# Edge embedding of the last 14 full groups as three products of rounded halves

## Chip, cores and metric

The kernel runs on one core of one Trainium2 chip. The time is device microseconds of a whole execution; its median over 3 runs is given. A profile records one further execution, instruction by instruction.

## The reference

One layer of a graph network over 3125 nodes of width 256, with 50,000 edges whose attributes have width 128, all in float32. The part that matters here:

```
xn  = layernorm(x)
e   = edge_attr @ W_edge + b_edge            # 50000x128 @ 128x256
msg = relu(xn[src] + e)
agg = segment_sum(msg, dst)                  # dst is sorted
h   = relu(((1+eps)*xn + agg) @ W1 + b1) @ W2 + b2, then a batch norm and a relu
x   = x + h + linear_attention(xn)
x   = x + mixture_of_8_experts(layernorm(x)) # two experts per node
```

## The kernel before, in words

Edges are taken in 66 groups: 65 full ones of 6 tiles of 128 edges and a tail of 80 edges. Every engine has its own instruction stream and walks the groups n = 0 to 65 in order; semaphores (counters that one engine raises and another waits on) tie them together. The order on each engine is written out by hand.

For group n the work is:
- SP (SyncE) loads the attributes (`load_edges`, L434) two groups ahead, into one of two buffers.
- PE (TensorE) turns the six 128x128 tiles with six transposes into PSUM banks 0 and 1 (`transpose_edges`, L444; the view of both banks is `eaT_out`). ACT (ScalarE) copies all 768 columns of them into the SBUF tile `eaT` (`copy_edges`, L490). PE multiplies each tile with the 128x256 matrix `w_edge` in float32 into banks 2 to 4, two tiles to a bank, called a pair (`embed_edges`, L452, product at L460).
- POOL (GpSimd) gathers the 128 source rows of each tile from a table in DRAM (L785), six gathers per group, into a ring of six pairs; the gather for a pair waits until VectorE has consumed the pair six before it.
- DVE (VectorE) adds the gathered rows to each pair (`add_nodes`, L531, L536), ACT applies the relu (L508), and PE multiplies the messages with a one-hot matrix of destination rows, which sums them per node (`aggregate`, L478, product at L486). DVE makes the one-hot matrix (`mark_window`, L512) and adds the sums of a group to `hT` (`add_window`, L554).

In iteration n, PE does the transposes of group n+1, the embedding of n, the sums of n-1 and then other work that is spread over the groups. DVE adds the window of n-2, marks n, adds the nodes of n, and then does other work. ACT copies the transposes of n+1 first and does the relus of n later. SP also streams the expert weights through a split into a high and a low half (`round_high`, `round_low` at L597, `store_split`), one piece per group.

The other work of iterations 51 to 65 (DEN0 is 51) is the attention: on PE the denominators of a chunk in odd iterations (L983) and the output product of a chunk in even ones (L994); on ACT the copies of both; on DVE four reciprocals of 128x224 per two groups (`attn_inverse`, L1615, instruction L1619) and a `attn_norm` (L1621, L1625). In iterations 55 and 61 DVE also reads six start columns from memory into registers (`windows_from`, L1629). In the same iterations SP loads the node features x again, five chunks of 625 KB for the use after the batch norm, one chunk per iteration from SP's iteration 51 on (L670 to L672). SP runs some iterations ahead of PE.

After the last group DVE sets `edges_done`, and the two-layer MLP with its batch norm, the routing and the experts follow. There the products already use rounded halves (type fp32r): for example L1061 to L1063 and L1167 do three products, high x high, high x low and low x high, in place of one float32 product.

Of the kernel before, what the change touches and what calls it, by code (L numbers as in the profile page):

```python
# [21 lines left out]
F32 = mybir.dt.float32  # L22
F32R = mybir.dt.float32r
# [10 lines left out]
P = 128  # L34
# [13 lines left out]
PAIRS = GT // 2  # L48
PIECES = 4
DEN0 = 2 * TILES + 1  # L50
RING = 6
WINDOW = P
WINDOWS = -(-NODES // WINDOW)
# [44 lines left out]
def build(nc, a, out):  # L98
    with ExitStack() as ctx:
        def sb(name, shape, dt=F32):  # L100
            return ctx.enter_context(nc.sbuf_tensor(name, shape, dt))
# [13 lines left out]
        hT_offset = next_offset()  # L115
        hT = sb("hT", [P, HALVES, H_COLS])
        qT = sb("qT", [P, HALVES, NODES_PAD])
        xs = sb("xs", [P, TILES, DIM])
        work_offset = next_offset()
        work = sb("work", [P, 9216])  # L120
# [73 lines left out]
        gstat = sb("gstat", [GROUPS, 4])  # L194
        w_edge = sb("w_edge", [P, DIM])

        eaT = sb("eaT", [P, 2, GT, P])
        w1 = sb("w1", [P, HALVES, DIM])
        w2_offset = next_offset()
        w2 = sb("w2", [P, HALVES, DIM])  # L200
# [102 lines left out]
        xg_in = [sem(f"xg_in{i}") for i in range(RING)]  # L303
        eaT_ps = sem("eaT_ps")
        eaT_ready = sem("eaT_ready")
        e_ready = sem("e_ready")
        sums_done = sem("sums_done")
        msg_ready = sem("msg_ready")
# [143 lines left out]
        def embed_edges(pe, n, u, fresh=False):  # L452
            pe.wait_ge(eaT_ready, n + 1)
            for q in range(PAIRS):
# [6 lines left out]
                                            start=True, stop=True)  # L461
                last.then_inc(e_ready, 1)

        def embed_tail(pe, n, u):
            pe.wait_ge(eaT_ready, n + 1)
            pe.wait_ge(sums_done, PAIRS * n)
            nc.tensor.matmul(bank[2][:, 0:DIM], eaT[:, u, 0], w_edge[:], start=True, stop=True).then_inc(e_ready, PAIRS)
# [22 lines left out]
        def copy_edges(act, n, u, fresh, alone=0):  # L490
            act.wait_ge(eaT_ps, n + 1)
            if not fresh:
                act.wait_ge(e_ready, PAIRS * (n - 1 + alone))
            nc.scalar.copy(eaT[:, u].rearrange("p (b k) c -> p b (k c)", b=2), eaT_out).then_inc(eaT_ready, 1)  # L494

        def copy_tail(act, n, u):
            act.wait_ge(eaT_ps, n + 1)
# [117 lines left out]
        def _(sp):  # L615
# [44 lines left out]
            for n in range(2, GROUPS - 1):  # L660
                load_edges(sp, n, n, n % 2, False)
                with nc.allow_non_contiguous_dma(reason="small columns of constants"):
                    for s, d in loads[2 * (n - 2):2 * (n - 1)]:
                        sp.dma_start(s, d).then_inc(consts_in, 16)
                if n >= STORE_LAG:
                    store_split(sp, n - STORE_LAG)
                if n >= RAWS + 3:
                    load_raw(sp, n - 3)
                c = n - 2 * TILES - 1
                if 0 <= c < CHUNKS:  # L670
                    for d, s in node_rows(a["x"], xs[:, c * CHUNK_TILES:(c + 1) * CHUNK_TILES], c):
                        sp.dma_start(s, d).then_inc(x_again, 16)  # L672
            load_tail(sp, GROUPS - 1, 1)
# [14 lines left out]
                sp.nop()  # L688

            sp.wait_ge(edges_done, 1)  # L690

            def store_x1(c):
                sp.wait_ge(x1_ready, 3 * c + 3)
# [167 lines left out]
        def _(pe):  # L861
# [62 lines left out]
            x_transpose(4)  # L924
            x_route(3)
            def transpose_group(n):
                transpose_edges(pe, n, n // 2, n % 2, n == 0, GT if n < GROUPS - 1 else 1).then_inc(eaT_ps, 1)

            def mix_kv(t):
# [72 lines left out]
            for n in range(GROUPS):  # L1002
                if n + 1 < GROUPS:
                    transpose_group(n + 1)
                if n < GROUPS - 1:
                    embed_edges(pe, n, n % 2, n == 0)
                else:
                    embed_tail(pe, n, n % 2)
                if n == 0:
                    pe.wait_ge(top_ready, 1)  # L1010
                    nc.tensor.transpose(bank[6][0:1, 0:GROUPS], gstat[:, 1:2], ident[0:GROUPS, 0:GROUPS]).then_inc(top_T, 1)
                if n == DEN0:
                    attn_weights()
                if n >= 1:
                    aggregate(pe, n - 1, (n - 1) % 2, n == 1)
                if n < 2 * TILES:
                    if n % 2 == 0:
                        mix_kv(n // 2)
                    else:
                        mix_q(n // 2)  # L1020
                        mix_context(n // 2)
                if n == 2 * TILES:
                    context_transpose()
                if n >= DEN0 and (n - DEN0) % 2 == 0 and (n - DEN0) // 2 < COL_CHUNKS:
                    attn_den((n - DEN0) // 2)
                if n >= DEN0 + 3 and (n - DEN0 - 3) % 2 == 0:
                    attn_out((n - DEN0 - 3) // 2)
# [186 lines left out]
        def _(act):  # L1214
# [79 lines left out]
                                         bias=cvec[:, BPROJ, o:o + 1]).then_inc(ao_ready, 1)  # L1294

            def copy_group(n):
                if n < GROUPS - 1:
                    copy_edges(act, n, n % 2, n < 2)
                else:
                    copy_tail(act, n, n % 2)  # L1300
# [4 lines left out]
            for n in range(GROUPS):  # L1305
                if n + 1 < GROUPS:
                    copy_group(n + 1)
                if 1 <= n <= 2 * TILES:
                    if n % 2 == 1:
                        mix_kv(n // 2)  # L1310
                    else:
                        mix_q(n // 2 - 1)
                if n == DEN0:
                    copy_attn_w()
                if n > DEN0 and (n - DEN0 - 1) % 2 == 0 and (n - DEN0 - 1) // 2 < COL_CHUNKS:
                    attn_den((n - DEN0 - 1) // 2)
                if n >= DEN0 + 4 and (n - DEN0 - 4) % 2 == 0:
                    attn_bias((n - DEN0 - 4) // 2)
                if n < GROUPS - 1:
                    relu_messages(act, n, n % 2)  # L1320
                else:
                    relu_tail(act, n, n % 2)
                if n == 2 * TILES:
                    act.wait_ge(consts_in, CONST_DMAS * 16)
                    copy_context()
                    nc.scalar.copy(b1T[:].rearrange("p e c -> p (e c)"), bank[6][:, 2 * P:2 * P + EXPERTS * HID_CHUNKS]
                                   ).then_inc(b1_ready, 1)
                if n >= 2:
                    round_high(act, n - 2)
                if n == 4:  # L1330
                    act.wait_ge(weights_in, WEIGHT_DMAS * 16)
                    nc.scalar.copy(w1_hi[:], w1[:]).then_inc(w12_high, 1)
                if n == 6:
                    nc.scalar.copy(w2_hi[:], w2[:]).then_inc(w12_high, 1)
            again = act.value_load(miss_i[0:1, 0:1], min_val=0, max_val=1)
            with act.If(again > 0):
                with act.Fori(0, WINDOWS) as w:
# [156 lines left out]
        def _(dve):  # L1494
# [140 lines left out]
            for n in range(GROUPS):  # L1635
                if n + 1 < GROUPS:
                    h_group(n + 1)
                last = n == GROUPS - 1
                if n >= 2:
                    add_window(dve, n - 2, starts[(n - 2) % GT], mixed_by(n + 1), n == 2)  # L1640
                if last:
                    mark_tail(dve, n % 2)
                elif n < 2 or n > 2 * TILES:
                    mark_window(dve, n, n % 2)
                else:
                    if n == 2:
                        dve.wait_ge(mx_ctx, 1)
                        step(nc.vector.tensor_copy(numbers, iota_f[:]))
                    mark_from_psum(dve, n, n % 2)
                if n % 2 == 1 and n < 2 * TILES:  # L1650
                    mix_k(n // 2)
                if n == 2 * TILES:
                    mask_context()
                c, late = (n - DEN0 - 1) // 2, (n - DEN0 - 1) % 2
                if 0 <= c < COL_CHUNKS and not last:
                    attn_inverse(c, 2 * late)
                if last:
                    add_tail(dve, n, n % 2)
                else:
                    add_nodes(dve, n, n % 2)  # L1660
                if n % 2 == 0 and 2 <= n <= 2 * TILES:
                    mix_q(n // 2 - 1)
                if n >= 1 and (n - 1) % GT == 0:
                    starts = windows_from(n - 1)
                if n >= 3:
                    round_low(dve, n - 3)
                if n == 5:
                    dve.wait_ge(w12_high, 1)
                    nc.vector.tensor_tensor(w1_lo[:], w1[:], w1_hi[:].bitcast(F32), ALU.subtract).then_inc(w12_low, 1)
                if n == 7:  # L1670
                    dve.wait_ge(w12_high, 2)
                    nc.vector.tensor_tensor(w2_lo[:], w2[:], w2_hi[:].bitcast(F32), ALU.subtract).then_inc(w12_low, 1)
                if 0 <= c < COL_CHUNKS and not last:
                    attn_inverse(c, 2 * late + 1)
                    if late:
                        attn_norm(c)
# [307 lines left out]
```

## Time and profile before

| what | value |
|---|---|
| median of 3 runs | 1009.96 us (1007.98 to 1011.74) |
| the profiled execution, its time | 1007.63 us |
| its span in the trace | 1005.9 us |
| mean granted TensorE clock | 0.967 |
| busy: PE, DVE, ACT, POOL | 929.3, 602.2, 539.8, 544.6 us |
| groups 51 to 65 | about 442 to 559 us of the span |

The span is the time from the first to the last recorded instruction. A busy share is a mean over stages that have different limits, so the stage that the change touches is read by itself, engine by engine, in order of time. The granted clock is 1.00 through all of that stage.

### The profile page before, as it was taken

How to read it: one execution, taken by the hardware profiler on the slowest of the kernel's cores; microseconds unless marked ns; L12 is line 12 of the kernel's file. 1: busy time of each engine (PE TensorE's matmuls, PEld its weight loads, DVE VectorE, ACT ScalarE, POOL GpSimd, SP SyncE). 2: the span in 40 equal slices, each digit the busy share in tenths (PEclk: the TensorE clock that was granted, in tenths of full speed). 3: DMA queues.
4: the chain of work that ended last, by engine and by line, in shares of the span. 5: the costliest groups of instructions: out<-in, count | busy, mean ns of one | idle time of the engine just before them, and what ended most of it. 6: DMA issues, size and time to landing. Idle time of an engine off the chain costs nothing.

```text
span 1005.9 us, 17445 instructions
## 1 busy us (share of the span) xinstructions
PE 929.3 (92%) x6055; PEld 827.3 (82%) x6055; DVE 602.2 (60%) x1099; ACT 539.8 (54%) x1068; POOL 544.6 (54%) x528
## 2 busy tenths in 40 slices
PE   5888999999999999999999986379999999999995
PEld 4677898898888888897888675378999999999994
DVE  5555665565665556659889778845544444555442
ACT  2744555454554545554454466846555666555652
POOL 3277777777777777777775004023444444444433
PEclk8899999999999999999999998589999999999998
DMA  9667888877878878899875104559798789878722
GB/s 246 196 165 213 273 256 261 258 256 245 273 231 278 266 243 271 258 296 332 263 239 172 64 1 147 203 208 384 239 314 301 239 287 301 282 251 300 244 44 27
DMA packets 93173, 234.59 MB, mean 233 GB/s; under 512 B 20425, under 2 KB 37843, under 8 KB 84122
## 3 DMA queue, kind: packets, MB, share of 16 engines
q1 hardware_dynamic: 56694, 116.95, 34.1%
q0 software_dynamic: 29136, 64.72, 26.4%
q10 hardware_dynamic: 7252, 51.75, 12.8%
q8 instruction: 52, 0.85, 0.4%
q14 instruction: 39, 0.32, 0.1%
HBM read 183.81 MB, written 50.23 MB: 233 GB/s over the span
## 4 chain that ended last, share of the span: by engine, by line
PE 65%; POOL 11%; DVE 7%; DMA 7%; issue 6%; ACT 3%; DVEq 0%; POOLq 0%; SPq 0%; ACTq 0%
PE banks L1167 15%; POOL work L785 11%; PE banks L486 10%; PE banks L1187 10%; PE banks L460 9%; PE banks L1189 5%; DMA work<-node_table,srcT 5%; PE banks L935 3%; PE banks L449 3%; PE banks L994 2%; PE banks L1074 2%; PE banks L1062 1%; PE banks L943 1%; PE banks L1151 1%; DMA wts<-in_src 1%
## 5 line engine op out<-in xcount | busy, mean ns | idle before, releaser
L785 POOL DMA_INDIRECT work<-node_table,srcT x391 | 382.9, 979 | 151.8 <-issue 110.0
L486 PEld LDWEIGHTS banks<-work 128*128 128x128 f32 x1560 | 184.2, 192 | 5.0 <-DVE hT L554 1.6
L486 PE MATMUL banks<-work 128*128 128x128 f32 x1560 | 184.9, 275 | 0.8 <-DVE hT L554 0.8
L508 ACT ACTIVATE work<-work 128x512 f32<-128x512 f32 x195 | 120.8, 630 | 119.2 <-DVE work L536 118.9
L460 PE MATMUL banks<-w_edge,eaT 128*128 128x256 f32 x780 | 179.4, 380 | 0.0
L536 DVE TENSOR_TENSOR work<-banks,work 128x512 f32<-128x512 f32 x195 | 128.2, 683 | 60.9 <-DMA work<-node_table,srcT 43.8
L1167 PE MATMUL banks<-xe_hi,wup 128*128 128x256 f32 x864 | 158.8, 285 | 3.9 <-DVE xe_lo L1914 3.9
L835 POOL DMA_INDIRECT out<-work,row_i x54 | 86.4, 1599 | 139.4 <-ACT work L1459 128.4
L460 PEld LDWEIGHTS banks<-w_edge,eaT 128*128 128x128 f32 x780 | 143.5, 191 | 17.1 <-issue 0.2
L1187 PE MATMUL banks<-wdown,hid_hi 128*128 x432 | 155.9, 403 | 0.0
L1922 DVE TENSOR_TENSOR hid_lo<-wts,hid_hi 128x512 fp32r<-128x512 f32 x108 | 72.4, 691 | 134.8 <-ACT hid_hi L1436 134.8
L1167 PEld LDWEIGHTS banks<-xe_hi,wup 128*128 128x128 f32 x864 | 136.1, 194 | 5.5 <-DVE xe_lo L1914 4.3
L1167 PE MATMUL banks<-xe_lo,wup 128*128 128x256 f32 x432 | 123.0, 285 | 0.0
L1189 PE MATMUL banks<-wdown,hid_lo 128*128 x432 | 121.3, 281 | 0.0
L494 ACT COPY eaT<-banks 128x768 f32<-128x768 f32 x65 | 51.9, 799 | 124.2 <-PE banks L449 124.0
L825 POOL DMA_INDIRECT work<-token_table,tok_i x54 | 55.6, 1030 | 96.3 <-PE banks L1151 45.3
L1443 ACT ACTIVATE wts<-banks,b1T 128x256 f32<-128x256 f32 x216 | 90.6, 472 | 28.0 <-PE banks L1167 22.4
L1187 PEld LDWEIGHTS banks<-wdown,hid_hi 128*128 128x128 f32 x432 | 81.2, 188 | 18.9
L1167 PEld LDWEIGHTS banks<-xe_lo,wup 128*128 128x128 f32 x432 | 83.8, 194 | 0.0
L1189 PEld LDWEIGHTS banks<-wdown,hid_lo 128*128 128x128 f32 x432 | 81.8, 189 | 0.0
L1436 ACT CAST hid_hi<-wts 128x512 fp32r<-128x512 f32 x108 | 64.1, 621 | 0.0
L449 PEld LDWEIGHTS banks<-ident,work 128*128 128x128 f32 x391 | 46.9, 143 | 20.5 <-issue 18.9
(258 smaller groups left out, 1207.3 us busy)
## 6 DMA issues: line engine op xcount, KB each, us to landing
wup<-split_table ACTq DMA_DIRECT2D x24, 2048.0 KB, 9.9
work<-in_edge_attr SPq DMA_DIRECT2D x65, 384.0 KB, 5.0
wts<-in_L_ffn_W SPq DMA_DIRECT2D x64, 256.0 KB, 4.6
split_table<-raw_hi SPq DMA_DIRECT2D x64, 256.0 KB, 2.6
split_table<-raw_lo SPq DMA_DIRECT2D x64, 256.0 KB, 4.1
wdown<-split_table SPq DMA_DIRECT2D x8, 2048.0 KB, 9.7
work<-node_table,srcT POOLq DMA_INDIRECT x391, 4.4
wup<-split_table SPq DMA_DIRECT2D x3, 2048.0 KB, 8.3
```

Of the source, the lines that this page charges most:

```text
L449: last = nc.tensor.transpose(bank[j // 3][:, (j % 3) * P:(j % 3 + 1) * P], ea[:, u, j], ident[:])
L460: last = nc.tensor.matmul(b[:, k * DIM:(k + 1) * DIM], eaT[:, u, 2 * q + k], w_edge[:], start=True, stop=True)
L486: last = nc.tensor.matmul(bank[5][:, h * P:(h + 1) * P], msg[:, u, j, h * P:(h + 1) * P], onehot[:, u, j], start=(j == 0), stop=(j == GT - 1))
L508: nc.scalar.activation(msg[:, u, 2 * q:2 * q + 2], msg[:, u, 2 * q:2 * q + 2], ACT.Relu).then_inc(msg_ready, 1)
L536: nc.vector.tensor_tensor(msg[:, u, 2 * q:2 * q + 2], bank[2 + q][:].rearrange("p (k c) -> p k c", k=2), xg[i % RING], ALU.add).then_inc(s ...
L785: pool.indirect_dma_start(out=xg[i % RING][0:rows, j % 2], out_offset=None, in_=node_table, in_offset=bass.IndirectOffsetOnAxis(ap=srcT[0: ...
L835: pool.indirect_dma_start(out=out, out_offset=bass.IndirectOffsetOnAxis(ap=row_i[:, i:i + 1], axis=0), in_=ys[:, i % YS], in_offset=None, ...
L1167: last = nc.tensor.matmul(bank[1 + q][:, (c % 2) * BLOCK:(c % 2 + 1) * BLOCK], w[:, s, cols], x[:, u, k], start=(k == 0 and m == 0), stop= ...
L1187: nc.tensor.matmul(b[:].rearrange("p (s c) -> p s c", s=2), hid_hi[:, u, k, cols], w_pair[:, :, k * DIM:(k + 1) * DIM], start=(k == 0), st ...
L1189: last = nc.tensor.matmul(b[:, 0:DIM], hid_lo[:, u, k, cols], w_set[:, k * DIM:(k + 1) * DIM], start=False, stop=(k == HID_CHUNKS - 1), sk ...
L1443: nc.scalar.activation(hid[:, u, c], bank[1 + q][:, (c % 2) * BLOCK:(c % 2 + 1) * BLOCK], ACT.Gelu, bias=b1T[:, bass.ds(e, 1), c]).then_in ...
L1922: nc.vector.tensor_tensor(hid_lo[:, u, 2 * q:2 * q + 2], hid[:, u, 2 * q:2 * q + 2], hid_hi[:, u, 2 * q:2 * q + 2].bitcast(F32), ALU.subtr ...
```

## The change

The full groups 51 to 64 (HALVED is 51) are embedded in another way.
- ScalarE's copy of the turned attributes writes a rounded tile `eaT_hi` (type fp32r, in the place of `eaT`). VectorE then computes `eaT_lo`, the PSUM original less the rounded copy, 128x768 elements, in its iteration n-1 for group n, between marking and adding (`low_edges`).
- TensorE multiplies each tile three times: high x high, high x low and low x high (`embed_halves`), 18 fp32r products per group where there were 6 float32 ones. It waits for the low half (`ea_low`) before it embeds group n, and before it overwrites PSUM with the transposes of group n+1.
- `w_edge` gets halves of its own, made once in iterations 8 (ScalarE) and 9 (VectorE).
- `eaT_lo` and the halves of `w_edge` lie in the first eight of the 25 tiles of `xs`. So chunks 0 and 1 of x can't be reloaded there meanwhile: SP's iterations 51 to 53 load chunks 2, 3 and 4, and chunks 0 and 1 are loaded after `edges_done`.

```diff
+HALVED = DEN0
+        eaT_hi = nc.alloc_sbuf_tensor_at("eaT_hi", [P, 2, GT, P], F32R, offset=eaT_offset)
+        eaT_lo = nc.alloc_sbuf_tensor_at("eaT_lo", [P, 2, GT, P], F32R, offset=xs_offset)
+        def embed_halves(pe, n, u):
+            if n == HALVED:
+                pe.wait_ge(w12_low, 3)
+            pe.wait_ge(ea_low, n - HALVED + 1)
+            for q in range(PAIRS):
+                pe.wait_ge(sums_done, PAIRS * (n - 1) + q + 1)
+                for k in range(2):
+                    for m, (ea_m, w) in enumerate(((eaT_hi, w_edge_hi), (eaT_hi, w_edge_lo), (eaT_lo, w_edge_hi))):
+                        last = nc.tensor.matmul(bank[2 + q][:, k * DIM:(k + 1) * DIM], ea_m[:, u, 2 * q + k], w[:],
+                                                start=(m == 0), stop=(m == 2))
+                last.then_inc(e_ready, 1)
+        def copy_high(act, n, u):
+            act.wait_ge(eaT_ps, n + 1)
+            act.wait_ge(e_ready, PAIRS * (n - 1))
+            nc.scalar.copy(eaT_hi[:, u].rearrange("p (b k) c -> p b (k c)", b=2), eaT_out).then_inc(eaT_ready, 1)
+        def low_edges(dve, n, u):
+            dve.wait_ge(eaT_ready, n + 1)
+            dve.wait_ge(e_ready, PAIRS * (n - 1))
+            nc.vector.tensor_tensor(eaT_lo[:, u].rearrange("p (b k) c -> p b (k c)", b=2), eaT_out,
+                                    eaT_hi[:, u].rearrange("p (b k) c -> p b (k c)", b=2).bitcast(F32), ALU.subtract
+                                    ).then_inc(ea_low, 1)
...
-                c = n - 2 * TILES - 1
-                if 0 <= c < CHUNKS:
+                c = n - 2 * TILES + 1
+                if 2 <= c < CHUNKS:
...
             sp.wait_ge(edges_done, 1)
+            for c in range(2):
+                for d, s in node_rows(a["x"], xs[:, c * CHUNK_TILES:(c + 1) * CHUNK_TILES], c):
+                    sp.dma_start(s, d).then_inc(x_again, 16)
...
             def transpose_group(n):
+                if n > HALVED:
+                    pe.wait_ge(ea_low, n - HALVED)
...
+                if n == 8:
+                    act.wait_ge(rows_ready, CHUNKS)
+                    nc.scalar.copy(w_edge_hi[:], w_edge[:]).then_inc(w12_high, 1)
...
                 if n == 2 * TILES:
                     mask_context()
+                if HALVED <= n + 1 < GROUPS - 1:
+                    low_edges(dve, n + 1, (n + 1) % 2)
...
+                if n == 9:
+                    dve.wait_ge(w12_high, 3)
+                    nc.vector.tensor_tensor(w_edge_lo[:], w_edge[:], w_edge_hi[:].bitcast(F32), ALU.subtract).then_inc(w12_low, 1)
```

## Rows read from the trace of the kernel before

**Rows 1.** Busy time by stretch, core 0: length, engines busy, granted clock, DMA share, GB/s

```profile
449.00:484.00 35.00, 33.77 (x203) 28.09 (x203) 28.83 (x35) 18.64 (x31) 26.86 (x27) 1.00 0.98 306
491.24:507.61 16.37, 16.37 (x98) 13.42 (x97) 15.16 (x19) 8.39 (x14) 12.40 (x14) 1.00 0.81 260
...
560.00:570.00 10.00, 8.53 (x35) 6.57 (x36) 8.76 (x12) 5.11 (x8) 0.00 (x0) 1.00 0.15 54
```

**Rows 2.** Chain of waits in order of time: start, us, what

```profile
464.09 7.38 DMA work<-node_table,srcT
...
515.04 2.59 PE banks L460 x12
517.63 2.68 PE banks L486 x24
520.31 3.01 PE banks L994 x8
...
600.44 1.14 DVE bn L1732 x2
...
693.37 5.76 PE banks L1167 x48
```

**Rows 3.** Timeline of DVE: start, us, instruction [idle before and releaser]

```profile
490.62 0.36 DVE L554 TENSOR_TENSOR hT<-banks,hT 128x256 f32 x1
490.90 0.94 DVE L512 TENSOR_TENSOR work<-iota_f,relT 128x768 f32<-128x768 f32 x1
491.76 1.54 DVE L1619 RECIPROCAL wts<-wts 128x224 f32<-128x224 f32 x1
...
498.14 0.42 DVE L554 TENSOR_TENSOR hT<-banks,hT 128x256 f32 x1
...
500.60 1.55 DVE L1619 RECIPROCAL wts<-wts 128x224 f32<-128x224 f32 x1 [1.18 <-ACT wts L1287]
...
505.87 0.36 DVE L554 TENSOR_TENSOR hT<-banks,hT 128x256 f32 x1
...
509.37 0.69 DVE L536 TENSOR_TENSOR work<-banks,work 128x512 f32<-128x512 f32 x1 [0.17 <-PE banks L460]
...
516.97 1.55 DVE L1619 RECIPROCAL wts<-wts 128x224 f32<-128x224 f32 x1 [1.65 <-ACT wts L1287]
...
529.55 0.69 DVE L597 TENSOR_TENSOR raw_lo<-wts,raw_hi 128x512 fp32r<-128x512 f32 x1 [2.25 <-issue]
...
546.76 0.42 DVE L554 TENSOR_TENSOR hT<-banks,hT 128x256 f32 x1
```

**Rows 4.** Timeline of DVE: its three waits for gathers between 452 and 484 us

```profile
455.32 0.69 DVE L536 TENSOR_TENSOR work<-banks,work 128x512 f32<-128x512 f32 x1 [0.30 <-DMA work<-node_table,srcT]
...
463.49 0.69 DVE L536 TENSOR_TENSOR work<-banks,work 128x512 f32<-128x512 f32 x1 [1.47 <-DMA work<-node_table,srcT]
...
471.57 0.69 DVE L536 TENSOR_TENSOR work<-banks,work 128x512 f32<-128x512 f32 x1 [0.36 <-DMA work<-node_table,srcT]
```

**Rows 5.** Timeline of POOL: gathers

```profile
511.97 0.95 POOL L785 DMA_INDIRECT work<-node_table,srcT  x1 [0.30 <-issue]
513.22 1.71 POOL L785 DMA_INDIRECT work<-node_table,srcT  x1 [0.30 <-issue]
515.24 0.95 POOL L785 DMA_INDIRECT work<-node_table,srcT  x1 [0.30 <-issue]
```

**Rows 6.** Timeline of SP's queue: one of the five reloads of x

```profile
458.02 0.99 SPq L672 DMA_DIRECT2D xs<-in_x  x2
```

**Rows 7.** Timelines of PE and ACT: transposes, and the copy that follows

```profile
506.79 0.82 PE L449 MATMUL banks<-ident,work 128*128 128x128 f32 x6
507.44 2.76 PE L460 MATMUL banks<-w_edge,eaT 128*128 128x256 f32 x12
...
507.64 0.80 ACT L494 COPY eaT<-banks 128x768 f32<-128x768 f32 x1 [2.58 <-PE banks L449]
```

**Rows 8.** Timeline of PE: the sums of group 64

```profile
555.77 2.84 PE L486 MATMUL banks<-work 128*128 128x128 f32 x24
```

More of the change, by code:

```diff
@@ L117, in build @@
         qT = sb("qT", [P, HALVES, NODES_PAD])
+        xs_offset = next_offset()
         xs = sb("xs", [P, TILES, DIM])
@@ L195, in build @@
         w_edge = sb("w_edge", [P, DIM])
+        eaT_offset = next_offset()
         eaT = sb("eaT", [P, 2, GT, P])
+        eaT_hi = nc.alloc_sbuf_tensor_at("eaT_hi", [P, 2, GT, P], F32R, offset=eaT_offset)
+        eaT_lo = nc.alloc_sbuf_tensor_at("eaT_lo", [P, 2, GT, P], F32R, offset=xs_offset)
+        w_edge_hi = nc.alloc_sbuf_tensor_at("w_edge_hi", [P, DIM], F32R, offset=xs_offset + 4 * 6 * DIM)
+        w_edge_lo = nc.alloc_sbuf_tensor_at("w_edge_lo", [P, DIM], F32R, offset=xs_offset + 4 * 7 * DIM)
         w1 = sb("w1", [P, HALVES, DIM])
@@ L305, in build @@
         eaT_ready = sem("eaT_ready")
+        ea_low = sem("ea_low")
         e_ready = sem("e_ready")
@@ L1004, in _ @@
                     transpose_group(n + 1)
-                if n < GROUPS - 1:
+                if HALVED <= n < GROUPS - 1:
+                    embed_halves(pe, n, n % 2)
+                elif n < GROUPS - 1:
                     embed_edges(pe, n, n % 2, n == 0)
@@ L1296, in copy_group @@
             def copy_group(n):
-                if n < GROUPS - 1:
+                if HALVED <= n < GROUPS - 1:
+                    copy_high(act, n, n % 2)
+                elif n < GROUPS - 1:
                     copy_edges(act, n, n % 2, n < 2)
```

## The prediction

> **What bounds it now.** I read the busy time by stretch first. Between 449 and 484 us the DMA engines are busy 0.98 of the time, and PE 33.77 of 35.00 us; in the pair of groups from 491.24 to 507.61 PE is busy for all of 16.37 us, DVE for 15.16, and the granted clock is 1.00 in both [rows 1]. So TensorE sets the pace of this stage, and VectorE is close behind it. The chain of waits shows what PE does in a group: 2.59 us of embedding, 2.68 of sums, 3.01 of attention output in every second group [rows 2]. It also shows one link that isn't PE: a gather issued at 464.09 that takes 7.38 us to land. The timeline of VectorE is then the view that decides, since the change takes work from PE and gives it to VectorE: from one add of a window to the one two groups later it is 505.87 - 490.62 = 15.25 us, of which 1.18 is a wait [rows 3], which leaves 14.07 us of work for a pair of groups.
>
> **TensorE's part.** Removed per group: 12 records of float32 product, 2.59 us, 216 ns apart [rows 2]. Added: 18 fp32r products of the same shape (128x128 against 256 columns). The experts run 48 of these in 5.76 us, 120 ns each with new weights every time [rows 2]; 18 x 0.120 = 2.16. That saves 0.43 us per group, 6.0 over 14 groups. The ends for one product are 120 and 216 ns, the pitch of a float32 record; I take 120, the same kind and shape. Per pair PE then needs 16.37 - 0.86 = 15.51 us.
>
> **VectorE's part.** Added: one subtraction of 128x768 per group from PSUM and SBUF, 14 in all. No row has it. The marking has its size and two operands: 0.94 us long, and the next instruction starts 491.76 - 490.90 = 0.86 after it [rows 3]. Low end: the 128x512 adds, 0.69 long, so something over 0.60; high end: the full 0.94. I take 0.86, because work queued back to back is what counts. The Trainium skill, in "VectorE: DVE Perf Modes", section "The DRAIN you can't avoid", says that the next operation does not start until the pipe is empty, which would price it at its whole length; by that the sum below is about 0.7 us worse. The trace disagrees with it by 0.08 us per instruction.
>
> VectorE's pair is then 14.07 + 1.72 = 15.79 us. Twice in the stage it also reads start columns into registers, 2.25 us in which nothing else runs [rows 3], once in three pairs: 0.75 per pair. Together 16.5 us, against 15.5 for PE now and 16.37 for the old period. VectorE becomes the bound, at the old pace or just above it: TensorE's saving isn't lost, but it turns into waits of PE for the window (a group's sums wait for `add_window`, L554).
>
> **POOL and ACT.** A gather is issued every 1.25 us, now and then 2.02 [rows 5], so a pair takes 15.0 to 15.8 us; POOL would allow half of the saving to be seen, not much more. ACT's copy stays as it is, 0.80 us [rows 7], with a rounded output: nothing. Where VectorE is late the new wait for it costs nothing: transposes end at 507.44, the copy runs from 507.64 to 508.44, and the subtraction comes after the marking of a VectorE that lags by more. The waits of PE for `ea_low` are for a pass made one iteration earlier: nothing. Iterations 8 and 9 get one 128x256 copy and one subtraction off the path, beside a PE that is the bound there: nothing, and under 1 us if it were not covered. In iteration 50 the pass delays the adds by 0.86; group 51 starts PE-bound and absorbs it.
>
> **SP's part.** Two chunks of x (each two DMAs issued in about 1 us [rows 6]) leave the full DMA stage, 1.25 MB or some 4 us at its 306 GB/s [rows 1], and come back after `edges_done`, when the DMA share is 0.15 [rows 1]. VectorE wants them only when the statistics are done, after 600 us [rows 2], some 35 us later; their issue ahead of the stores of x costs nothing there. In the full stage gathers land sooner. VectorE's waits for them are 0.30 + 1.47 + 0.36 = 2.13 us [rows 4], and the edge load that PE waited for lands sooner as well.
>
> **The sum.** Take VectorE's stream from the last late gather (its add at 471.57 [rows 4]) to its add of a window at 546.76 [rows 3]. In between it waits 1.18 + 1.65 + 4 x 0.17 = 3.51 us (the 0.17 stands four times, the other two once [rows 3]), and nine passes come in: 9 x 0.86 = 7.74. So the add moves to 546.76 + 7.74 - 3.51 = 550.99. Behind it stand, in a row, the add itself (0.36) and its handover, 0.40, sums 2.68, attention output 3.01 [rows 2], the tail's embedding of two records, 0.43, and sums 2.68: 560.2. Before, the sums of group 64 began at 555.77 and ran 2.84 [rows 8]: 558.6. That is +1.6 us. Against it, the start of that stretch: with the gathers in time it comes 2.13 sooner, less the two passes of 0.86 that used to fit into the waits, 0.4 us. Net **+1.2 us**. The profiled execution took 1007.63 us, span 1005.9; it would take 1008.8. It stands 2.3 us below the median of 1009.96, from which I forecast: 1009.96 + 1.2, about **1011 us**. With the bounds of the pass (0.60 to 0.94) and of the relief (0 to 2.1) this case goes from 1008 to 1013.5.
>
> **Rivals.**
> 1. *The saving comes through* (chance 0.28). VectorE's passes fall into its idle time or its work is shorter than I count, and PE stays the bound. For: DVE's busy rows have 1.2 us of room in a pair and PE's have none [rows 1]. Against: a pair adds 1.72 us. What it gives: 0.43 us in the 8 to 10 groups after the late gathers, -3.4 to -4.3; with the DMA relief and all 14 groups up to -8 (6.0 and what PE idled in 449 to 484, 1.2, and nearby). That is 1006.6 down to 1002, and 0.08 of the chance lies below 1005.
> 2. *A ring of waits, slower* (0.08). The window of n-2 lets PE begin the sums of n-1; behind them stand the attention output, the transposes of n+2, ScalarE's copy, and then VectorE's new pass in its next iteration. Rows give 0.40 + 2.68 + 3.01 + 0.66 + 0.20 + 0.80 + 0.06 = 7.8 us for the ring [rows 2, 7]. VectorE's own work over the same way is an iteration without the norm, 505.87 - 498.14 - 1.18 = 6.55, the pass 0.86, and the next window and marking, 491.76 - 490.62 = 1.14: 8.55 us [rows 3]. So it has 0.7 us of slack, and decides when the handovers are slower than that: each us above costs about 6 us, once in each of six pairs. With 1 us too much: 1011 + 6 = 1017. Against: the handovers of 0.2 us are measured [rows 7].
> 3. *The products don't run at the experts' pace* (0.02). At 216 ns each, embedding takes 18 x 0.216 = 3.89 us, +1.3 per group, +18 in all: 1028. Against: 48 products in 5.76 us [rows 2].
>
> **Numbers.** Forecast 0.62, the saving 0.28, the ring 0.08, the pace 0.02. Half a per cent, about what a measurement of this kernel can tell from no change, is 5 us: under 1004.9 or over 1015. Faster 0.08, all from rival 1; slower 0.08, from rivals 2 and 3 less the mild rings; the same 0.84. The range for 8 in 10 takes the forecast's own 1008 to 1013.5 and reaches into rivals 1 and 2: 1005 to 1015.5.
>
> **What would show it.** Right: in the stage of groups 55 to 63 DVE is busy nearly without waits, PE's embedding is near 2.2 us for 18 products, and PE idles before L486 with L554 as releaser, 0.5 to 1 us per group and more after the register reads; two groups take 16.2 to 16.6 us. The gathers between 450 and 470 land in about 5 us. The subtraction shows 0.93 to 0.96 us. Wrong: PE has no idle time and a pair takes 15.5 (rival 1); VectorE waits for the copy in L494 at each pass (rival 2); the clock falls below 1.00 in PE's new gaps, which the sum leaves out.

## The result, and the profile after

The changed kernel takes 1008.09 us (median of 22 runs, 1004.36 to 1010.79) against 1010.82 us for the kernel before in the same sessions (22 runs). The ratio is 0.9970 with a 95% interval of 0.9959 to 0.9981: 3 us faster. The forecast was 1.2 us slower. The time lies in the stated range and within the half per cent called "the same", but on the other side of zero, and the interval excludes zero: the change was forecast in the wrong direction, about 4 us off. The profiled execution took 1004.36 us, 3.3 less than the one before.

Busy time by stretch of the changed kernel answers to [rows 1] (length; busy time of PE, of PEld, which is PE's loading of weights, of DVE, ACT and POOL; granted clock, DMA share, GB/s):

```profile
449.00:484.00 35.00, 33.69 (x251) 29.59 (x250) 33.19 (x41) 17.42 (x29) 27.03 (x27) 1.00 0.88 281
...
500.00:515.70 15.70, 15.65 (x111) 13.12 (x110) 15.67 (x20) 8.39 (x14) 12.05 (x12) 1.00 0.79 250
```

DVE is busy in 15.67 of 15.70 us, and PE in 15.65, so the busy row doesn't tell which of the two is the bound. The waits do. VectorE has none between 453 and 551 us, and TensorE waits for it once in a pair of groups. The chain of waits at one such place:

```profile
497.27 0.42 DVE hT L586
497.70 0.04 issue
497.74 2.96 PE banks L506 x24
```

PE's embedding had ended at 497.54, and its sums could start only at 497.74, behind the add of the window. VectorE is the bound, as forecast, but in this stretch PE has only 0.2 us per pair to spare, where the forecast had it idle for 0.5 to 1 us per group. The DMA share of the full stage fell from 0.98 to 0.88.

The groups of the stage from 449 to 550 us, changed kernel (count | busy us, mean ns | idle before):

```profile
L480 PE MATMUL banks<-w_edge_hi,eaT_lo 128*128 128x256 f32 x78 | 21.8, 280 | 0.0
...
L524 DVE TENSOR_TENSOR eaT_lo<-banks,eaT_hi 128x768 fp32r<-128x768 f32 x12 | 11.4, 947 | 1.6 <-ACT eaT_hi L519 1.6
L519 ACT CAST eaT_hi<-banks 128x768 fp32r<-128x768 f32 x12 | 9.6, 802 | 6.1 <-PE banks L457 6.1
```

The pass is 947 ns long and the rounded copy costs ScalarE what the plain one did. The 280 ns of a product are the length of its record; records overlap, and what counts is the time from one to the next. The chain of waits gives the pace of the products, answering to the 2.59 us of [rows 2]:

```profile
450.07 2.12 PE banks L480 x18
452.19 2.68 PE banks L506 x24
```

18 products in 2.12 us, 118 ns each. Now VectorE's timeline, answering to [rows 3]: two starts of the window add, two groups apart, and one pass between them.

```profile
481.55 0.41 DVE L586 TENSOR_TENSOR hT<-banks,hT 128x256 f32 x1
...
489.15 0.94 DVE L544 TENSOR_TENSOR work<-iota_f,relT 128x768 f32<-128x768 f32 x1
490.01 0.95 DVE L524 TENSOR_TENSOR eaT_lo<-banks,eaT_hi 128x768 fp32r<-128x768 f32 x1
490.88 1.54 DVE L1663 RECIPROCAL wts<-wts 128x224 f32<-128x224 f32 x1
...
497.27 0.41 DVE L586 TENSOR_TENSOR hT<-banks,hT 128x256 f32 x1
...
544.47 0.41 DVE L586 TENSOR_TENSOR hT<-banks,hT 128x256 f32 x1
```

A pair takes 497.27 - 481.55 = 15.72 us, and the pass 490.88 - 490.01 = 0.87. The window add that stood at 546.76 is at 544.47. The forecast had put it at 550.99, or at 550.6 with the earlier start of the stretch.

What was missing is seen in iteration 55, at the register reads. Kernel before, chain of waits and then VectorE's timeline (DVEq is DVE's sequencer, the part that waits on semaphores, reads registers and hands instructions to the engine):

```profile
476.84 0.86 DVE work L536 x2
477.70 0.07 issue
477.77 0.89 DVEq L1630
...
480.85 0.05 issue
```

```profile
476.84 1.82 DVE L536 TENSOR_TENSOR work<-banks,work 128x512 f32<-128x512 f32 x3
480.96 0.69 DVE L597 TENSOR_TENSOR raw_lo<-wts,raw_hi 128x512 fp32r<-128x512 f32 x1 [2.30 <-issue]
```

The same place in the changed kernel, chain and timeline:

```profile
475.05 1.41 DVEq L1674
476.46 0.21 DVE wts L1663
...
476.68 0.06 DVE work L568
...
477.88 0.18 DVEq L1674
```

```profile
475.13 1.54 DVE L1663 RECIPROCAL wts<-wts 128x224 f32<-128x224 f32 x1
476.59 1.81 DVE L568 TENSOR_TENSOR work<-banks,work 128x512 f32<-128x512 f32 x3
478.33 0.68 DVE L629 TENSOR_TENSOR raw_lo<-wts,raw_hi 128x512 fp32r<-128x512 f32 x1
```

In both kernels the six reads take the sequencer 3.0 us here, 477.77 to 480.79 and 475.05 to 478.06. By the trace they are one load of 1.41 us and six register operations 0.28 us apart. In iteration 61 the load takes only 0.8 us, and the six reads 2.75 us before and 2.44 after.

What differs is when they start. The sequencer takes waits in order, so the reads stand behind the waits of the third add: one for its gather and one for PE's third pair. In the changed kernel the last of these was met at 475.01 (PE, whose embedding ends at 474.84), and the reads start at 475.05. VectorE itself lags and begins the adds only at 476.59, so the sequencer reads while the reciprocal and the adds run. No gap is left, in iteration 55 or in 61. In the kernel before, VectorE is no later than what feeds it. In iteration 55 PE's third pair was there at 477.00, but the gather landed at 477.65, and the reads start at 477.77; in iteration 61 PE's pair came last, at 526.58, and the reads start at 526.62. Only the rest of the adds runs beside them, and 2.30 and 2.25 us are left over.

### The profile page after: what moved, and what is told of

It is laid out like the page before. It is cut to its first block, busy times and chain, and to the rows that moved or that the text cites. A ratio compares the mean times of both kernels' runs of the same rounds, so it can differ in the third digit from the quotient of the medians.

```text
span 1002.5 us, 17642 instructions
## 1 busy us (share of the span) xinstructions
PE 922.8 (92%) x6139; PEld 825.1 (82%) x6139; DVE 612.7 (61%) x1114; ACT 540.1 (54%) x1069; POOL 547.6 (55%) x528
## 4 chain that ended last, share of the span: by engine, by line
PE 49%; POOL 17%; DVE 11%; issue 10%; DMA 8%; ACT 3%; DVEq 1%; POOLq 0%; SPq 0%; ACTq 0%
POOL work L820 17%; PE banks L1206 15%; PE banks L1226 10%; DMA work<-node_table,srcT 6%; PE banks L506 5%; PE banks L1228 5%; DVE work L568 2%; PE banks L468 2%; PE banks L1113 2%; PE banks L972 2%; DVE wts L1663 2%; PE banks L1101 1%; PE banks L457 1%; PE banks L1190 1%; DMA wts<-in_src 1%
## 5 line engine op out<-in xcount | busy, mean ns | idle before, releaser
L870 POOL DMA_INDIRECT out<-work,row_i x54 | 90.2, 1671 | 152.8 <-DMA out<-work,row_i 94.1
L468 PE MATMUL banks<-w_edge,eaT 128*128 128x256 f32 x612 | 140.5, 379 | 0.0
L468 PEld LDWEIGHTS banks<-w_edge,eaT 128*128 128x128 f32 x612 | 112.3, 190 | 13.2
L514 ACT COPY eaT<-banks 128x768 f32<-128x768 f32 x51 | 40.7, 799 | 81.3 <-PE banks L457 79.1
L1503 ACT ACTIVATE work<-work,slot_f 128x256 f32<-128x256 f32 x54 | 27.6, 510 | 63.2 <-DVE work L1982 63.2
```

The costliest lines, as they stand in the source:

```text
L468: last = nc.tensor.matmul(b[:, k * DIM:(k + 1) * DIM], eaT[:, u, 2 * q + k], w_edge[:], start=True, stop=True)
L870: pool.indirect_dma_start(out=out, out_offset=bass.IndirectOffsetOnAxis(ap=row_i[:, i:i + 1], axis=0), in_=ys[:, i % YS], in_offset=None, ...
```

## Experiments

Theory A: VectorE became the bound as forecast, but the reads, 2 x 2.3 us of the sum, are no work for a VectorE that lags. Rival B: the thinner traffic of the reloads brought the gain. Rival C: VectorE isn't the bound, and the pass is free. Each kernel was timed beside the kernel before, in 6 runs (e1, e2) or 12; a ratio has that kernel as 1, and 0.001 is 1 us.

### e1: the reads held to the pace of VectorE's work

```diff
+                    if n > HALVED:
+                        dve.wait_ge(sums_done, PAIRS * (n + 1))
                     starts = windows_from(n - 1)
```

> The changed kernel, with a wait for VectorE's own three adds put ahead of the register reads of iterations 55 and 61, so that its sequencer can't read ahead of its work. Theory A (the forecast failed on the reads: they are no work for a VectorE that lags, because its sequencer does them while queued instructions run): a gap of 2.3 to 3 us comes back before the split of the expert weights in both iterations, and with VectorE as the bound all of it is seen: 4.5 to 6 us above the changed kernel, 1.5 to 3 above the kernel before. Theory B (the reads have no part in it; the gain came from the thinner traffic of the reloads, or from a cheaper pass): no gap and the time of the changed kernel, 2.5 to 3 us below the kernel before.

Measured: 1013.9 us against 1010.25, ratio 1.0057 (1.0035 to 1.0079), 3.7 us above the kernel before by the medians where the changed kernel is 3 below. VectorE's timeline of e1 (the bracket has the idle time before the instruction):

```profile
483.12 0.69 DVE L629 TENSOR_TENSOR raw_lo<-wts,raw_hi 128x512 fp32r<-128x512 f32 x1 [3.23 <-issue]
...
495.90 0.96 DVE L524 TENSOR_TENSOR eaT_lo<-banks,eaT_hi 128x768 fp32r<-128x768 f32 x1 [1.03 <-ACT eaT_hi L519]
...
534.12 0.69 DVE L629 TENSOR_TENSOR raw_lo<-wts,raw_hi 128x512 fp32r<-128x512 f32 x1 [2.62 <-issue]
...
546.90 0.96 DVE L524 TENSOR_TENSOR eaT_lo<-banks,eaT_hi 128x768 fp32r<-128x768 f32 x1 [1.03 <-ACT eaT_hi L519]
```

Both gaps are back, 3.23 and 2.62 us, and each is followed two iterations later by a wait of 1.03 us for ScalarE's copy: together 7.9 us of idle VectorE. By the medians e1 is 6.4 us above the changed kernel, by the ratios 8.8 (1.0057 and 0.9970, each uncertain by 0.001 to 0.002). The effect of the gaps was expected (4.5 to 6) and came out somewhat larger; the second wait was not expected.

PE's timeline and the busy row of the same place show where the second wait comes from:

```profile
486.79 4.57 PE L506 MATMUL banks<-work 128*128 128x128 f32 x24 [3.93 <-DVE hT L586]
```

```profile
487.00:490.40 3.40, 3.40 (x18) 3.40 (x18) 3.40 (x5) 0.00 (x0) 2.12 (x3) 0.51 0.94 356
```

PE idled 3.93 us for the late window add. Then the granted clock stood at 0.5 (1.2 GHz) for 3.4 us, and the 24 sums took 4.57 us where they take 2.84 in the changed kernel. The transposes behind them and ScalarE's copy came late by that, and VectorE waited. The same follows the second gap, at 538.2 us, after 2.75 us of idle PE. This is the sign that the prediction named and left out of its sum, the clock in PE's new gaps; it makes rival 2's ring close. e9 below has one gap with the lower clock and the 1.03 us behind it, and one gap without either. By this, about 2 us of the 7.9 come with the clock and are no direct part of the reads. B said that nothing would change, and it is out as the whole explanation.

### e2: without VectorE's pass

The low half of the attributes is left out; the high half is multiplied in its place. PE's waits for the low half go too: it waits for ScalarE's copy instead.

```diff
-((eaT_hi, w_edge_hi), (eaT_hi, w_edge_lo), (eaT_lo, w_edge_hi))
+((eaT_hi, w_edge_hi), (eaT_hi, w_edge_lo), (eaT_hi, w_edge_hi))
...
-                if HALVED <= n + 1 < GROUPS - 1:
-                    low_edges(dve, n + 1, (n + 1) % 2)
```

> The changed kernel without VectorE's pass: the third product of each tile takes the high half of the attributes once more, so the low half is left out of the result. PE has the same 18 products. If VectorE is the bound at 15.73 us for two groups, PE takes over at 15.51, with waits of VectorE for PE and ScalarE, and the gap at the register reads is back, mostly hidden: 0.5 to 2.5 us faster than the changed kernel, 3.5 to 5.5 below the kernel before. If PE or the gathers were the bound already, the pass costs nothing and the time stays that of the changed kernel.

Measured: 1005.75 against 1010.25, ratio 0.9952 (0.9936 to 0.9968). That is 1.8 us below the changed kernel, as theory A has it, but the two intervals overlap, so by time alone C isn't excluded. The timeline tells more:

```profile
461.25 0.69 DVE L568 TENSOR_TENSOR work<-banks,work 128x512 f32<-128x512 f32 x1 [1.07 <-DMA work<-node_table,srcT]
...
480.13 0.69 DVE L629 TENSOR_TENSOR raw_lo<-wts,raw_hi 128x512 fp32r<-128x512 f32 x1 [2.53 <-issue]
...
500.92 1.55 DVE L1661 RECIPROCAL wts<-wts 128x224 f32<-128x224 f32 x1 [1.65 <-ACT wts L1324]
```

Without the pass VectorE waits again, for gathers, for ScalarE, and at the reads of iterations 55 and 61 (2.53 and 1.91). In the changed kernel it had none of these waits between 453 and 551 us, so there it was the bound: C is out by the trace. The gap at 480.13 is followed here as well by 3.4 us at half clock (from 484.0), so this kernel gives back part of what it saves.

### e3: the pass without the cheaper products

The changed kernel, with `embed_edges` and `copy_edges` for all full groups. The pass, which here subtracts `eaT`, its waits and the moved reloads stay.

```diff
-                if HALVED <= n < GROUPS - 1:
-                    embed_halves(pe, n, n % 2)
-                elif n < GROUPS - 1:
+                if n < GROUPS - 1:
                     embed_edges(pe, n, n % 2, n == 0)
```

> The changed kernel with the float32 products for all groups: VectorE's pass and the moved reloads stay, TensorE's saving is undone. Theory: PE is the bound again at 16.37 us for two groups, VectorE with 15.8 fits beside it: the time of the kernel before, within 1.5 us either way. If the gain came from the reloads alone, it stays: 2 to 3 us below.

Measured: 1010.08 against 1010.25, ratio 1.0000 (0.9984 to 1.0015). The busy row of one pair, and the reads of iteration 55:

```profile
491.24:507.61 16.37, 16.37 (x98) 13.43 (x97) 16.34 (x20) 8.38 (x14) 12.59 (x13) 1.00 0.78 250
```

```profile
479.31 1.82 DVE L568 TENSOR_TENSOR work<-banks,work 128x512 f32<-128x512 f32 x3
481.43 0.69 DVE L629 TENSOR_TENSOR raw_lo<-wts,raw_hi 128x512 fp32r<-128x512 f32 x1 [0.30 <-issue]
```

PE is the bound again at 16.37 us a pair, and 14 passes of VectorE cost nothing that the interval shows. They make VectorE late, and the gaps at the reads shrink to 0.30 and 0.21 us. In e4 below, which has the moved reloads and no pass, they are 2.51 and 2.26. So it is the pass that shrinks them: it pays for part of itself.

### e4: only SP's part

```diff
-                c = n - 2 * TILES - 1
-                if 0 <= c < CHUNKS:
+                c = n - 2 * TILES + 1
+                if 2 <= c < CHUNKS:
```

with chunks 0 and 1 behind `edges_done`.

> The kernel before with only SP's part of the change: chunks 2, 3 and 4 of x reloaded in iterations 51 to 53, chunks 0 and 1 after the edges. Theory A: PE's waits in 449 to 484 us shrink by about 1 us and nothing else changes: 0 to 1.3 us below the kernel before. Theory B (the reloads are where the gain came from): 2 to 3 us below. VectorE's waits for gathers between 450 and 475 us fall below 1 us, from 2.1, in both.

Measured: 1009.54 against 1010.25, ratio 0.9995 (0.9984 to 1.0005). At most 1.6 us by the interval, so rival B's 2 to 3 us are excluded. The second expectation failed: VectorE still waited 0.67 and 2.34 us for gathers after 450 us in the profiled execution, not below 1. The traffic did get thinner: the median landing time of the gathers issued from 450 to 470 us is 5.5 us, against 7.2 in the kernel before. Which gather is late seems to vary from one execution to the next by more than this moved it; one trace per kernel doesn't show how much. The gaps at the reads stay, 2.51 and 2.26 us.

### e5: the changed kernel with its reloads at their old times

```diff
-                c = n - 2 * TILES + 1
+                c = n - 2 * TILES - 1
```

(the condition 2 <= c stays, so chunks 2 to 4 come in iterations 53 to 55)

> The changed kernel with chunks 2, 3 and 4 of x reloaded in SP's iterations 53 to 55, where the kernel before has them, so that the full DMA stage keeps its traffic; chunks 0 and 1 stay behind the edges. If the thinner traffic of that stage is worth something to the change: 0.3 to 1.3 us above the changed kernel, VectorE's waits for gathers between 450 and 475 us back at about 2 us. If not: the changed kernel's time, 2.5 to 3 below the kernel before.

Measured: 1009.37 against 1011.00, ratio 0.9977 (0.9961 to 0.9993), 0.7 us above the changed kernel and inside its uncertainty: inconclusive. The landing time is back at 7.4 us, from 4.8. VectorE's waits for gathers in that window are 1.28 us, not 2. In this trace PE idled 2.54 us behind the late gather, 3.4 us at half clock followed (from 470.2), VectorE then waited 1.02 us for ScalarE's copy, and 0.33 us of the first gap came back. e4's trace has the same drop, from 469.1 after 2.38 us of idle PE. So a late gather may cost more than its own wait. How often the thinner traffic prevents one, a single trace doesn't tell: e4 bounds the reloads' part to 1.6 us at most, and e5 doesn't narrow it.

### e6 and e7: the halves from group 31 and from group 10 on

```diff
-HALVED = DEN0
+HALVED = 31
```

(10 in e7)

> The changed kernel with the three products from group 31 on: 20 more groups. In those VectorE has no reciprocals and waits for gathers, so its pass is free and PE has 0.43 us less per group. If PE sets the pace of groups 31 to 50 wherever no gather is late, about half of 20 x 0.43 shows: 2 to 6 us below the changed kernel. If POOL with a gather each 1.25 us, 7.5 us per group plus its longer ones, is as slow as PE was there: within 1 us of the changed kernel.

> The same from group 10 on: 41 more groups. PE theory: 6 to 12 us below the changed kernel. POOL theory: within 1.5 us of it, with PE idle and VectorE waiting for gathers in more groups.

Measured: 1007.44 and 1008.33 against 1011.00, ratios 0.9970 (0.9957 to 0.9984) and 0.9978 (0.9961 to 0.9995). Neither differs from the changed kernel, although PE has up to 41 x 0.47 = 19 us less to do. The POOL theory holds, with one miss: in e7 VectorE doesn't wait more for gathers (22 waits of 35.7 us together between 60 and 440 us, 36 of 58.6 in the changed kernel), since the passes fill that time. PE idles there for 22.4 us, against 10.8 in the changed kernel, and a part of the saving may go into a lower clock: the mean granted clock of e7's runs is 0.961, against 0.968, and its trace has 13.6 us at half clock between 239 and 413 us. The last gather of each kernel, POOL's timeline: the kernel before, the changed one, and e7.

```profile
544.05 0.99 POOL L785 DMA_INDIRECT work<-node_table,srcT  x1 [0.30 <-issue]
```

```profile
543.43 0.92 POOL L820 DMA_INDIRECT work<-node_table,srcT  x1 [0.30 <-issue]
```

```profile
541.62 0.91 POOL L820 DMA_INDIRECT work<-node_table,srcT  x1 [0.30 <-issue]
```

391 gathers from 43.3 to 544.05 us are 1.28 us each. In the traces of the kernel before, the changed one, e2, e6 and e7 no gather waits more than the usual 0.30 us, so nothing holds POOL up, and its stream sets the length of the edge stage. What the other engines can lose or win is how far they end behind it. From the start of the last gather to VectorE's memset that ends the edges it is, by the traces:

| kernel | last gather | memset | difference |
|---|---|---|---|
| before | 544.05 | 561.15 | 17.1 |
| changed | 543.43 | 557.21 | 13.8 |
| e1, reads in step | 550.13 | 566.90 | 16.8 |
| e2, no pass | 543.71 | 558.07 | 14.4 |
| e3, pass only | 545.29 | 562.25 | 17.0 |
| e4, reloads only | 546.75 | 563.80 | 17.1 |
| e5, reloads kept | 544.97 | 561.26 | 16.3 |
| e6, from group 31 | 548.68 | 562.08 | 13.4 |
| e7, from group 10 | 541.62 | 556.28 | 14.7 |
| e8, reads moved | 545.40 | 562.28 | 16.9 |
| e9, reads twice | 548.73 | 565.01 | 16.3 |

The changed kernel, e2, e6 and e7 end 13 to 15 us behind the last gather, all the others 16 to 17. The last gather itself differs by some us from trace to trace, also where nothing holds POOL up (541.62 to 548.68), so single traces don't compare whole times. In e1 part of its lateness is the edit's own: POOL waited for VectorE there, up to 3.5 us at a time. From the memset to the end of the program it is 444.8 us before, 445.3 in the changed kernel and 446.8 in e8, which reloads all of x early: no cost of the late chunks is seen.

### e8: the reads of the kernel before, moved

```diff
+                if n >= 1 and (n - 1) % GT == 0 and n > DEN0:
+                    starts = windows_from(n - 1)
```

behind `attn_norm` instead of behind the adds.

> The kernel before with the register reads of iterations 55 and 61 moved behind the reciprocal and the norm of their iteration, so that its sequencer reads while those run. VectorE's gaps of 2.3 us ahead of the split go or fall below 0.5, and since PE is the bound there the time stays: 0 to 0.7 us below the kernel before. If the gaps cost the kernel before their length: 3 to 4.5 below.

Measured: 1012.36 against 1011.00, ratio 1.0016 (1.0001 to 1.0030). Both expectations missed:

```profile
481.29 1.09 DVE L1625 SCALAR_TENSOR_TENSOR wts<-wts,qT 128x896 f32<-128x896 f32 x1
485.29 0.42 DVE L554 TENSOR_TENSOR hT<-banks,hT 128x256 f32 x1 [2.90 <-issue]
```

The gap didn't go, it moved, and it is longer: 2.90 us in iteration 55 and 2.47 in 61. The norm has a wait for VectorE's own reciprocals (`den_inv`), so the sequencer can't pass it before they have ended, and only the norm's 1.09 us is left to read beside. And now the gap stands ahead of the window add, which PE waits for.

### e9: the reads made twice in the changed kernel

```diff
+                    if n > HALVED:
+                        windows_from(n - 1)
                     starts = windows_from(n - 1)
```

> The changed kernel with the register reads of iterations 55 and 61 made twice, one set after the other. In the changed kernel the sequencer's reads end within about 0.3 us of the end of the three adds that run meanwhile, so a second set of 2.9 us finds nothing left to hide it: a gap of 2 to 3 us ahead of the split in both iterations, 4 to 6 us above the changed kernel, 1 to 3 above the kernel before. If a VectorE that lags hides any number of reads: the changed kernel's time and no gap.

Measured: 1012.49 against 1010.21, ratio 1.0031 (1.0009 to 1.0053), 6 us above the changed kernel by the ratios.

```profile
483.25 0.69 DVE L629 TENSOR_TENSOR raw_lo<-wts,raw_hi 128x512 fp32r<-128x512 f32 x1 [2.92 <-issue]
```

The lead of the sequencer was just enough for one set. In iteration 55 a second one of 3.0 us is exposed for 2.92. In iteration 61 a set takes 2.4 us, and the gap is 1.74:

```profile
533.36 0.69 DVE L629 TENSOR_TENSOR raw_lo<-wts,raw_hi 128x512 fp32r<-128x512 f32 x1 [1.74 <-ACT raw_hi L623]
```

The row names ScalarE's cast as the releaser, but this instruction takes the cast of the iteration before, which was done at 525.54; the second set of reads ends at 533.18. Behind the first gap the clock drops as in e1 (from 487.3, after 3.05 us of idle PE) and a wait of 1.03 us follows; behind the second, with 1.87 us of idle PE, neither. Together VectorE idles 5.7 us, against 6 us by the ratios.

## Why the prediction was wrong, point by point

- **TensorE's part** was right: 0.120 us forecast per product, 0.118 measured; 2.16 and 2.12 us per group.
- **VectorE's pass** was right: 0.86 us forecast from the start of one to the start of the next, 0.87 measured, and 0.947 long. The prediction set the Trainium skill ("VectorE: DVE Perf Modes", "The DRAIN you can't avoid") against this row, and read it too narrowly: the same section says that a next operation that isn't held starts earlier. The queued passes here start 0.08 us before the end of the one ahead, so the trace doesn't contradict the page.
- **VectorE becomes the bound** was right: 14.07 + 1.72 = 15.79 us of work in a pair forecast, 15.72 measured, and PE's sums wait for the window add, by 0.2 us in a pair. With the 0.75 us of reads the forecast had 16.5 us; that part is the next point.
- **The step that failed** is "it also reads start columns into registers, 2.25 us in which nothing else runs, once in three pairs: 0.75 per pair". It took a gap that a waiting VectorE had for work that a busy VectorE would have to do. The sum counted 3.51 us of waits as absorbed and left the two gaps, 2.30 and 2.25, standing; in the changed kernel they measure zero. Take them out as well and the net of +1.2 becomes 1.2 - 4.55 = -3.3 us, against -3.4 in the span and a ratio worth -3.0. e1 puts the gaps back and is above the kernel before, e3 against e4 shows the pass shrink them, and e9 shows how much lead there was. In iteration 55 the gap of the kernel before also had 0.65 us of a late gather in it.
- **The smaller terms.** That -3.3 and -3.4 agree so closely is partly luck, because four smaller errors cancel. The start of the stretch came earlier by more than the forecast 0.4 us: the last add of group 54 starts at about 470.5 instead of 471.57, 0.7 us more. The sum priced the passes from start to start, but took the waits and gaps as the idle time in the brackets; from start to start the six waits are 4.2 us and not 3.51 and the two gaps 4.7 and not 4.55, some 0.85 us in all. Against these, behind the last window add it took 9.8 us, not 9.2, to the end of the sums of group 64 (544.47 to 554.30), and from there to the end of the program 0.9 us more than before.
- **SP's part** had the landing times right (4.8 us, forecast about 5), and its worth stays open: e4 allows 1.6 us at most. Rival 3 (slow products) didn't occur. Rival 2's ring isn't closed in the changed kernel; in e1, e5 and e9 it closes for 1.02 to 1.03 us each time that the granted clock has dropped behind idle time of PE. Rival 1, given 0.28, had the right sign for another reason: PE didn't stay the bound.
- **POOL** was priced right (1.25 us a gather) but read too narrowly. The forecast asked what it allows per pair; e6 and e7 show that it sets the length of the edge stage, and that the change could only shorten what comes behind the last gather.

## What to carry to other kernels

An idle gap of an engine isn't work. Before it goes into a sum, ask whether it is the sequencer's own time (register reads, waits) and whether that runs beside queued instructions once the engine lags; a lag of 1.75 us behind PE (476.59 - 474.84) took 2.3 us gaps away here. Take waits and lengths by one measure, best from start to start. Place register reads behind instructions whose waits are met early, and not behind one that waits for the engine's own result. And where one stream, here the gathers, is close to the bound throughout, price a change by the distance between its end and the end of the stage.

## What the runs showed of the hardware

- VectorE's sequencer does six reads of register values in 3.0 us in iteration 55 and in 2.4 to 2.8 in 61, one load and six register operations 0.28 us apart. They run beside instructions that are already queued, and start 0.04 us after the last semaphore that those wait for (475.01 and 475.05, 526.58 and 526.62). With nothing queued they are idle time, with a wait on VectorE's own adds 3.23 us of it (e1).
- After PE had idled 3.93 and 2.75 us (e1), 3.05 (e9), 2.63 (e2), 2.54 (e5) and 2.38 (e4) its granted clock was 0.5 for 3.4 us; 24 sums then took up to 4.58 us in place of 2.84 to 2.94. After 1.87 us of idle time in e9 and 1.24 in the changed kernel it stayed at 1.00.
- Three fp32r products of 128x128 by 128x256 take 0.353 us where the float32 one takes 0.432 (2.12/6 and 2.59/6).
- A gather of 128 rows is issued each 1.25 us at best, and on the average of 391 each 1.28 to 1.30 in the eleven traces.
